# Layer norms by batch-norm statistics, with a power on GpSimd and the rows applied by ScalarE, in a fused attention, state-space and feed-forward kernel

### What is the reference?

```python
def _layernorm(x, axis=-1, eps=1e-05):
    m = jnp.mean(x, axis=axis, keepdims=True)
    v = jnp.var(x, axis=axis, keepdims=True)
    return (x - m) / jnp.sqrt(v + eps)

def rmsnorm(x, w):
    return x * jax.lax.rsqrt(jnp.mean(x * x, axis=-1, keepdims=True) + EPS) * w

def block(x, norm_w, ...):
    h = mamba_mixer(rmsnorm(x, norm_w), ...)
    return h + x                     # x is the layer-normed input

h = _L0_tok_ref(x, ...)              # q, k, v, gamma * scores, PReLU
h = jnp.concatenate([h, txt], axis=1)
h = h + _L0_attn_ref(_layernorm(h), ...)   # forward block + backward block
h = h + _L0_ffn_ref(_layernorm(h), ...)    # top-k router, FFN, and its own residual
```

### Which lines change?

VectorE takes `bn_stats` of each tile of 64 features and `bn_aggr` of its result, which gives mean and variance. GpSimd computes (variance + eps) to the power -0.5 and the shift from them in five or six operations on at most 8 values per partition. ScalarE applies scale and shift to the rows, a tile at a time, with `Identity`. The root by logarithm and exponential, the Newton step and VectorE's passes over the rows are gone, and so is the table load ahead of the last root. In the first norm the rows of the residual (x + 2 * normed x) are written in a step of their own, later in ScalarE's list. The sum of residual and normed rows, which GpSimd added at the end, is now a second set of `Identity` rows.

```diff
-        x_sq = sb("x_sq", [P, NC, TC, DM])
+        x_plus = sb("x_plus", [P, NC, TC, DM])
         x_rms = sb("x_rms", [P, NC, TC, 2, DM])
-        stat = sb("stat", [P, NC, 13, TC])
-        S1, MEAN, VAR, VE, LOG, R0, NW, RSTD = 0, 1, 2, 3, 5, 7, 9, 11
+        moments = sb("moments", [P, NT, 6])
+        mean_var = sb("mean_var", [P, NT, 2])
+        minus_mean = sb("minus_mean", [P, NT])
+        power, shift = sb("power", [P, 2, NT]), sb("shift", [P, 2, NT])
+        half = sb("minus_half", [P, 2, TC])
+        gain = sb("gain", [P, NT])
...
+            def coefficients(c):
+
+                n, at = chunk_ready(c) - 1, tiles(c)
+                mean, var = mean_var[:, at, 0], mean_var[:, at, 1]
+                pool.wait_ge(averaged, TC * (n + 1))
+                g_.tensor_scalar(power[:, 0, at], var, 0.25, 0.25 * EPS, ALU.mult, ALU.add).then_inc(coef, 1)
+                g_.tensor_scalar(power[:, 1, at], var, 1.0 + EPS, EPS * EPS, ALU.mult, ALU.add).then_inc(coef, 1)
+                g_.tensor_scalar(minus_mean[:, at], mean, -1.0, 0.0, ALU.mult, ALU.add).then_inc(coef, 1)
+                pool.wait_ge(half_set, 1)
+                pool.wait_ge(coef, COEF_OPS * n + 2)
+                g_.tensor_tensor(power[:, :, at], power[:, :, at], half[:, :, :], ALU.pow).then_inc(coef, 1)
+                pool.wait_ge(coef, COEF_OPS * n + 4)
+                g_.tensor_tensor(shift[:, :, at], power[:, :, at],
+                                 minus_mean[:, at].rearrange("p (o t) -> p o t", o=1).to_broadcast([P, 2, TC]),
+                                 ALU.mult).then_inc(coef, 1)
+                g_.tensor_scalar(gain[:, at], power[:, 0, at], 1.0, 1.0, ALU.mult, ALU.add).then_inc(coef, 1)
+
+            def coefficients3(m):
+
+                c = FINAL_ORDER[m]
+                at = tiles(c)
+                mean, var = mean_var[:, at, 0], mean_var[:, at, 1]
+                pool.wait_ge(averaged, NT + TC * (m + 1))
+                pool.wait_ge(resid_done, NC)
+                g_.tensor_scalar(power[:, 0, at], var, 1.0, EPS, ALU.mult, ALU.add).then_inc(coef3, 1)
+                g_.tensor_scalar(minus_mean[:, at], mean, -1.0, 0.0, ALU.mult, ALU.add).then_inc(coef3, 1)
+                pool.wait_ge(coef3, COEF3_OPS * m + 1)
+                g_.tensor_tensor(power[:, 0, at], power[:, 0, at], half[:, 0, :], ALU.pow).then_inc(coef3, 1)
+                pool.wait_ge(coef3, COEF3_OPS * m + 3)
+                g_.tensor_tensor(shift[:, 0, at], power[:, 0, at], minus_mean[:, at], ALU.mult).then_inc(coef3, 1)
+                g_.tensor_scalar(power[:, 1, at], power[:, 0, at], 1.0, 1.0, ALU.mult, ALU.add).then_inc(coef3, 1)
...
                     pool.wait_ge(ret_mm, 2 * NI)
-                    pool.wait_ge(ln, LN_OPS * 2 + 7)
-                if J == 1:
-                    pool.wait_ge(ln, LN_OPS * 3)
+                    pool.wait_ge(prelu, 2 * PRELU_OPS)
...
+            coefficients(2)
             finish_delta(0)
             delta_x(0)
+            coefficients(0)
             for u in range(NU):
                 for j in range(PAIRS):
                     c_product(u, j)
+                    if u == 0 and j == 0:
+                        coefficients(1)
+                    if u == NU - 1 and j == 0:
+                        coefficients3(0)
                     if u == 0 and j == 0:
                         g_.memset(xl_t[:, :], 1.0).then_inc(ones_row, 1)
                     if j == 3 and u + 1 < NU:
@@ -308,9 +348,8 @@
                         delta_x(u + 1)
 
 
-            for m, c in enumerate(FINAL_ORDER):
-                pool.wait_ge(n3, N3_OPS * (m + 1))
-                g_.tensor_tensor(x_sum[:, tiles(c), :], resid[:, tiles(c), :], xl[:, tiles(c), :], ALU.add).then_inc(x_summed, 1)
+            coefficients3(1)
+            coefficients3(2)
...
-            def root(c):
+            def rms_rows(c):
 
                 n = chunk_ready(c) - 1
-                act.wait_ge(ln, LN_OPS * n + 7)
-                a.activation(stat[:, c, LOG:LOG + 2, :], stat[:, c, VE:VE + 2, :], ACT.Ln).then_inc(ln_log, 1)
-                act.wait_ge(ln_log, n + 1)
-                a.activation(stat[:, c, R0:R0 + 2, :], stat[:, c, LOG:LOG + 2, :], ACT.Exp, scale=-0.5).then_inc(ln_exp, 1)
+                act.wait_ge(coef, COEF_OPS * (n + 1))
+                for t in range(TC):
+                    k = TC * c + t
+                    last = a.activation(x_rms[:, c, t, :, :],
+                                        resid[:, k, :].rearrange("p (o d) -> p o d", o=1).to_broadcast([P, 2, DM]), ACT.Identity, scale=power[:, 1, k:k + 1],
+                                        bias=shift[:, 1, k:k + 1])
+                last.then_inc(rms_done, 1)
+
+            def residual_rows(c):
+
+                act.wait_ge(rms_done, chunk_ready(c))
+                for t in range(TC):
+                    k = TC * c + t
+                    last = a.activation(resid[:, k, :], resid[:, k, :], ACT.Identity, scale=gain[:, k:k + 1],
+                                        bias=shift[:, 0, k:k + 1])
+                last.then_inc(resid_done, 1)
+
+            def final_rows(m, out_rows, kind, done):
+
+                c = FINAL_ORDER[m]
+                act.wait_ge(coef3, COEF3_OPS * (m + 1))
+                for t in range(TC * c, TC * (c + 1)):
+                    last = a.activation(out_rows[:, t, :], resid[:, t, :], ACT.Identity, scale=power[:, kind, t:t + 1],
+                                        bias=shift[:, 0, t:t + 1])
+                last.then_inc(done, 1)
...
-            root(2)
+            rms_rows(2)
...
-            root(0)
+            rms_rows(0)
...
-                    if u == NU - 1 and j == 0:
-                        root3(0)
-                    if u == 0 and j == 1:
-                        root(1)
+                    if u == 0 and j == 2:
+                        rms_rows(1)
...
                     if u == 0 and j == 6:
                         normed(1)
+                        residual_rows(2)
+                    if u == 1 and j == 5:
+                        residual_rows(0)
+                    if u == 1 and j == 6:
+                        residual_rows(1)
+                    if u == NU - 1 and j == 1:
+                        final_rows(0, xl, 0, xl_done)
                     if u + 2 < NU and j == (7 if u == 0 else 6):
                         z_copy(u + 2)
                     if u == NU - 1 and j == 2:
                         turned(0)
                     if u == NU - 1 and j == 4:
                         weight_row(0)
+                        final_rows(0, x_sum, 1, x_summed)
 
             def hidden(m):
                 for hg in range(2):
@@ -513,18 +571,18 @@
                                         ACT.Identity, bias=W["b_2"][rows, 0:1])
                 last.then_inc(y_t_done, 1)
 
-            root3(1)
+            final_rows(1, xl, 0, xl_done)
             turned(1)
             weight_row(1)
             hidden(0)
-
-            nc.scalar.preload_act_table_set("natural_log_exp_and_others")
-            root3(2)
+            final_rows(1, x_sum, 1, x_summed)
+            final_rows(2, xl, 0, xl_done)
             turned(2)
             weight_row(2)
             ffn_out(0)
             hidden(1)
             hidden(2)
+            final_rows(2, x_sum, 1, x_summed)
...
-            def newton(st, r, x):
-
-                return [
-                    lambda: v.tensor_tensor(st(NW), st(R0), st(R0), ALU.mult),
-                    lambda: v.tensor_tensor(st(NW), st(NW), st(x), ALU.mult),
-                    lambda: v.tensor_scalar(st(NW), st(NW), -0.5, 1.5, ALU.mult, ALU.add),
-                    lambda: v.tensor_tensor(st(r), st(NW), st(R0), ALU.mult),
-                ]
+            def statistics(n, c):
+
+                for t in range(TC):
+                    v.bn_stats(moments[:, TC * c + t, :], resid[:, TC * c + t, :]).then_inc(stats_done, 1)
+                for t in range(TC):
+                    dve.wait_ge(stats_done, TC * n + t + 1)
+                    v.bn_aggr(mean_var[:, TC * c + t, :], moments[:, TC * c + t, :]).then_inc(averaged, 1)
 
             def norm(c):
 
-                n = chunk_ready(c) - 1
-                x, xm, xn = resid[:, tiles(c), :], x_mid[:, c, :, :], x_sq[:, c, :, :]
-
-                def st(k):
-                    return stat[:, c, k, :]
-
-                def both(k):
-                    return stat[:, c, k:k + 2, :]
-
-                twice = xm.rearrange("p t (o d) -> p t o d", o=1).to_broadcast([P, TC, 2, DM])
-                factor = st(RSTD + 1).rearrange("p (t o q) -> p t o q", o=1, q=1).to_broadcast([P, TC, 2, DM])
-
-
-                steps = [
-                    lambda: v.tensor_reduce(st(S1), x, AX_X, ALU.add),
-                    lambda: v.tensor_scalar(st(MEAN), st(S1), 1.0 / DM, None, ALU.mult),
-                    lambda: v.tensor_tensor(xm, x, over(st(MEAN), DM), ALU.subtract),
```

(93 more changed lines are left out.)

### Where does the old version spend its time?

One profiled execution on the slowest core, in us unless ns is written; L12 is line 12 of the kernel. 1 busy time (PEld: TensorE's weight loads), 2 busy tenths in 40 slices (PEclk: granted clock), 3 DMA queues, 4 the chain that ended last, 5 costly groups with the idle time before them and its releaser, 6 DMA issues. The chain is left out here.

```text
span 286.1 us, 3275 instructions; the slowest of 8 cores (279.6 to 286.1 us)
## 1 busy us (share of the span) xinstructions
PE 251.9 (88%) x1013; PEld 92.8 (32%) x1013; DVE 231.5 (81%) x312; ACT 133.4 (47%) x217; POOL 133.9 (47%) x73
## 2 busy tenths in 40 slices
PE   7989989867979999999999999999959898377791
PEld 3622325212222324333433333332312333033351
DVE  3824762959878799999999999999997999826783
ACT  1656021223842786369535963396413144043550
POOL 3003000046397559765966596668736366400101
PEclk9999985575895899999999999999995999859597
DMA  7991000000000000000000000000000000000002
GB/s 199 284 325 49 0 1 0 0 0 0 1 2 0 0 0 2 1 1 2 0 0 0 2 0 1 0 2 1 0 2 0 0 1 0 2 0 0 0 0 58
DMA packets 4841, 6.71 MB, mean 23 GB/s; under 512 B 2292, under 2 KB 2420, under 8 KB 4824
## 3 DMA queue, kind: packets, MB, share of 16 engines
q1 hardware_dynamic: 4000, 5.51, 6.6%
q10 hardware_dynamic: 824, 1.00, 1.2%
HBM read 6.11 MB, written 0.39 MB: 23 GB/s over the span
## 5 line engine op out<-in xcount | busy, mean ns | idle before, releaser
L409 ACT ACTIVATE psum<-psum,a_neg 128x512 f32<-128x512 f32 x96 | 60.4, 659 | 81.8 <-PE psum L536 80.5
L294 POOL TENSOR_TENSOR front<-states,c_all 128x1024 f32<-128x1024 f32 x24 | 56.4, 2352 | 62.1 <-DVE stat L932 29.2
L536 PE MATMUL psum<-du,pick 32*128 32x512 f32 x192 | 73.0, 730 | 12.1 <-DVE states L956 10.0
L536 PE MATMUL psum<-delta,pick 32*128 32x512 f32 x192 | 82.8, 708 | 0.0
L294 POOL TENSOR_TENSOR front<-gamma,c_all 128x1024 f32<-128x1024 f32 x24 | 56.5, 2354 | 25.8 <-DVE gamma L973 25.8
L956 DVE TENSOR_TENSOR states<-psum,b_all 128x1024 f32<-128x1024 f32 x48 | 57.9, 1207 | 12.6 <-PE psum L536 6.4
L973 DVE TENSOR_TENSOR_SCAN states<-psum,states 128x512 f32<-128x512 f32 x48 | 57.8, 1244 | 0.0
L973 DVE TENSOR_TENSOR_SCAN gamma<-psum,gamma,states 128x512 f32<-128x512 f32 x32 | 39.1, 1263 | 0.0
L536 PEld LDWEIGHTS psum<-delta,pick 32*128 32x128 f32 x192 | 25.1, 201 | 35.5 <-issue 34.3
L536 PEld LDWEIGHTS psum<-du,pick 32*128 32x128 f32 x192 | 25.3, 206 | 26.8 <-issue 24.5
L536 PE MATMUL psum<-front,ssm_weights 128*32 128x512 f32 x192 | 28.7, 652 | 2.7 <-POOL front L294 2.7
(11 more groups left out here) (125 smaller groups left out, 249.4 us busy)
## 6 DMA issues: line engine op xcount, KB each, us to landing
gamma<-in_gamma_t SPq DMA_DIRECT2D x8, 512.0 KB, 13.5
ssm_weights<-in_pack_ssm ACTq DMA_DIRECT2D x1, 708.0 KB, 9.8
front<-in_first SPq DMA_DIRECT2D x1, 504.0 KB, 4.6
ffn_weights<-in_pack_ffn SPq DMA_DIRECT2D x1, 391.5 KB, 14.2
out<-x_rms SPq DMA_DIRECT2D x1, 256.0 KB, 2.6
mix_weights<-in_pack_mix ACTq DMA_DIRECT2D x1, 128.5 KB, 7.6
resid<-in_txt ACTq DMA_DIRECT2D x1, 128.0 KB, 5.9
out<-x_rms SPq DMA_DIRECT2D x1, 128.0 KB, 2.8
```

The source lines that it names most:

```text
L294: g_.tensor_tensor(y_part[:, J % 4, :, :], h[d][:, 2 * j:2 * j + 2, :], c_all[:, u % 2, :].rearrange("p (o t) -> p o t", o=1).to_broadcast ...
L409: a.activation(o[:, :], o[:, :], ACT.Exp, scale=a_neg[:, n:n + 1]).then_inc(decay_done, 1)
L536: return t_.matmul(o, lhsT, rhs, start=start, stop=stop, **kw)
```

### How fast was the old version?

| | |
|---|---|
| time, median of 2 | 290.05 us (289.87 to 290.23) |
| the profiled execution | 287.89 us |
| its span, slowest core (core 2) | 286.1 us |
| spans of the 8 cores | 279.6 to 286.1 us |
| PE (TensorE) busy | 251.9 us, 88% |
| DVE (VectorE) busy | 231.5 us, 81%, 312 instructions |
| ACT (ScalarE) busy | 133.4 us, 47%, 217 instructions |
| POOL (GpSimd) busy | 133.9 us, 47%, 73 instructions |

### Faster or slower?

Change in run time: -3.2%.

The kernel after takes 277.51 us (median of 11, 276.69 to 281.3) against 287.27 us for the kernel before, timed beside it (median of 10; the 290.05 us shown above is the median of the first two). The ratio is 0.9683, with a 95% interval of 0.964 to 0.9725: 3.2% faster, which is 9.1 us of 287.27. The forecast was 284.5 us, a gain of 5.5 us.

What follows compares the result with a forecast made beforehand. VectorE was taken to limit where the change acts. Terms of 0.5 - 1.5 - 2.5 - 1.3 - 0.7 = -5.5 us gave 284.5 us, between 280.5 and 289.5 us.

Steps and rivals of the forecast that it cites:

- the first norm3: Norm of chunk 1 between the last two units, in the stretch VectorE fills: 2.5 of 3.3 us gained.
- an operation of 2.12 us in the second norm3: One of the tiny dependent steps in an old norm, which costs VectorE about 4.6 us in all.
- a granted clock of 0.89 between 210 and 240 us: TensorE's clock there, busy 25.75 of 30 us, while VectorE, busy 27.67 us, was taken as the limit.
- The norms at the start: First two norms, hidden behind loads and TensorE; ScalarE's rows now precede its query and retained copies: 0.5 us lost.
- The norm of chunk 1: Early norm placed where TensorE's clock limits: 1.5 of 3.3 us gained.
- The two late norms: Second and third norm3: 6.3 us becomes about 5, 1.3 gained; 4.6 us becomes about 3.9, 0.7 gained.
- The small GpSimd steps: In the second norm3's new chain, about 1.5 us of them, estimated from VectorE's small steps.
- The way to the other side: GpSimd's power and small steps take near 1 us each, late norms 3 us longer, ending at 292 us; slower by over 2%: 0.07.
- VectorE's saved work, some 20 us: Across the norms, eight small operations (1.3 us) replace about 4.6 us each; only part lies on the path.

### Why was the prediction wrong?

The direction was right, the time was not: 277.5 us lies below the range of 280.5 to 289.5 us, and the gain is 9.1 us instead of 5.5. The sum was taken off 290.05 us, the median of two executions; the kernel before took 287.27 us in ten, so 2.8 of the 7.0 us by which the time was missed come from the base. The rest is a gain larger than the sum (9.1 us by the ratio, 9.8 by the medians), and comes from the terms below.

- **The main cause is the first norm3, and its term was mis-sized.** The forecast gave it 2.5 us, because VectorE would do 3.3 us less in a stretch that it fills. It took VectorE's time as the whole price. That stretch, scan pairs 32 to 44 of 48, fell from 51.8 to 45.6 us by the median of the cores, a gain of 6.2. With only this norm made new in the old kernel, the time fell by 7.7 us (ratio 0.9734, interval 0.9684 to 0.9785) and the stretch took the same 45.6 us. The parts can be read off, as medians of the eight cores. VectorE's product for the next scans comes 3.3 us sooner behind the norm's first operation (0.78 us for 4.04). From the scan behind it to the gate, the next VectorE product that had to wait for TensorE, it takes 1.8 us less (6.2 for 8.0). The norm's second half behind the gate is gone, 1.1 us. That is the 6.2 us. So VectorE's own part was 4.4 us, not 3.3, of which nothing was absorbed, and TensorE's part of 1.8 us was not in the sum at all.
- **What was missed in it, first: one small operation was waiting, not working.** The forecast quoted an operation of 2.12 us in the second norm3, but only as a sign of dear small steps. The same step stood in the first norm3: it scaled four values, which took 0.17 us elsewhere, and it took 2.10 us on every core. GpSimd's product, begun 0.27 us earlier, ran beside it, and the step ended 0.03 us behind that product each time, so some 1.9 us of it were waiting. That GpSimd was the cause is read from these times; no run took the product away. The Trainium skill's page "SBUF — State Buffer", section "Who interferes with whom", states that VectorE's two-port modes, into which `tensor_scalar` can fall, and GpSimd exclude each other, and that the one that issues second waits for the whole instruction of the first. It also states that a VectorE instruction with two SBUF inputs contends with a GpSimd instruction that reads SBUF. The traces agree: in the run with more matmuls in TensorE's idle time a `tensor_tensor` of the same size took 1.49 us and ended 0.02 us behind GpSimd's product. By the same section one SBUF input outside those modes does not contend, and here four `bn_stats` and four `bn_aggr` took 0.58 and 0.36 us in a row beside a GpSimd product of 2.35 us.
- **Second: TensorE idled behind the held product and lost its clock.** It waited 3.10 us and then ran at a granted clock of 0.50, the lower of its two levels, so that VectorE had to wait for it in turn. Holding VectorE for 2.34 us with unused reductions at the same place in the new kernel made the stretch 4.1 us longer: 2.3 us, and 1.8 us up to the gate. Filling the 3.1 us of idle time in the old kernel with matmuls of zeros kept the clock at 1.00 and gave the same 1.8 us back up to the gate, but the norm's second half then held TensorE up for 2.47 us, the clock fell there, and that kernel took 1% more time. The forecast saw a granted clock of 0.89 between 210 and 240 us and took it as given; it is 0.99 after. The Trainium skill's page "TensorE: Matmul & The Clock Gate", section "What's actually happening", has the gate's level follow how busy the array has been. The trace agrees: 1.00 up to the wait, 0.50 behind it.
- **The norms at the start: 0.5 us lost was forecast, 3.3 us measured.** The forecast had ScalarE's rows ahead of its copies and priced that too low. The copy that counts is the second retained one, queued behind the power (1.65 us) and four rows (together 1.65 us). With this copy put ahead of the rows the first scan started 3.1 us earlier; whether the whole kernel gains by it is not clear (ratio to the kernel before 0.9583, interval 0.9524 to 0.9642, against 0.964 to 0.9725).
- **The norm of chunk 1: 1.5 us forecast.** From the first scan to pair 8 of the 48 scan pairs the kernel after took 35.5 us for 39.5 core by core, 4.0 less. It is not the late start made up for, because with the start put right the same part took 34.8 us. No run separates how much of it is the norm itself and how much TensorE's clock, which shifts in this stretch in all kernels. Together with the start's loss it was to bring 1.0 us; by the medians pair 8 starts at 88.9 us for 89.0, so the two brought next to nothing.
- **The two late norms: 2.0 us forecast together, 0.8 us measured.** From the end of the last scan to the second norm's transpose it takes 5.9 us for 6.4, and from the start of the last addition to the third norm's transpose 4.8 for 5.2. The small GpSimd steps were guessed from VectorE's 0.17 us, and these were right (0.19 us); the power among them takes 1.0 us, and four ScalarE rows of 64 take 1.4 us, not 0.9. Core by core the part behind the last scan became 1.4 us shorter (35.5 for 36.9), so another 0.6 us came between and behind these norms. TensorE was at half clock for 8 us there and not 12, and ScalarE loads a table once and not three times; no run isolates either.
- **The way to the other side did not come.** It asked for 1 us from every small GpSimd step; only the power costs that.

The forecast of VectorE's saved work, some 20 us, was right (21.3 us). What the 20 us are worth was decided for the most part in one place out of six.

### What carries over to other kernels?

Look for the place where a side job stands between two operations that another engine waits for; its price there is its time, plus what TensorE's lower clock costs behind the idle time that it makes, and 2.3 us of it cost 4.1 here. A tiny VectorE operation with a long time in the profile may be waiting: look at what GpSimd runs beside it and whether both end together, before its work is moved. When a job moves to an in-order engine that has idle time, check what stands behind it in that engine's list; here the order of two lines moved the first scan by 3.1 us.

### What did the runs show of the hardware that was not expected?

- A power on GpSimd takes 1.01 us for 128x4 values and 1.65 us for 128x8, where the same engine's multiplication or addition takes 0.19 to 0.20 us for either: some 0.16 us per further value of a partition.
- Four `bn_stats` of 128x64 take 0.58 to 0.60 us in a row and four `bn_aggr` 0.36 us, though the profile gives each a mean of 213 and 155 ns: they overlap. Seven reductions of 128x256 take 2.34 us in a row, 0.33 us each, where a single one shows 0.42.
- Matmuls of zeros that filled TensorE's idle time of 3.1 us kept its clock at 1.00, but the fall came at the next gap, 2.47 us long, on all eight cores. A single gap of 2.09 us, made by reductions on VectorE, was followed by a granted clock of 0.50 on all eight.
- Behind the last scan the same work took 35.2 to 35.5 us on cores that were at half clock for 8 to 12 us of it, and 38.8 to 39.3 us on cores that were so for about 23 us. Which course a core takes varies between cores of one execution; why is open.
